# Attention mix of 80 tiles moved from the last pass into three neighbour passes

**Profiler page.** One profiled execution on the slowest core, in us unless ns is written; L12 is line 12 of the kernel. 1 busy time (PEld: TensorE's weight loads), 2 busy tenths in 40 slices (PEclk: granted clock), 3 DMA queues, 4 the chain that ended last, 5 costly groups with the idle time before them and its releaser, 6 DMA issues. The chain is left out here.

```text
span 2841.5 us, 46597 instructions
## 1 busy us (share of the span) xinstructions
PE 2572.4 (91%) x13418; PEld 2146.4 (76%) x13418; DVE 1735.1 (61%) x4108; ACT 1055.3 (37%) x2000; POOL 1159.1 (41%) x1423
## 2 busy tenths in 40 slices
PE   6999999999999999776999786999784999999998
PEld 5888888888888888654788664888663877877776
DVE  4555455554545454354555453555455999999996
ACT  2232323232332323232344332444234555555553
POOL 3343444334433534253222352222445655555551
PEclk9999999999999999888999897999896999999999
DMA  4222212321132112353777654777545344434431
GB/s 137 59 75 87 70 58 65 94 72 58 58 101 73 58 58 87 74 124 61 233 238 238 203 94 116 238 238 239 143 73 134 124 124 123 130 122 132 127 117 51
DMA packets 147022, 334.18 MB, mean 118 GB/s; under 512 B 61815, under 2 KB 61879, under 8 KB 144191
## 3 DMA queue, kind: packets, MB, share of 16 engines
q1 hardware_dynamic: 107264, 302.24, 35.1%
q0 software_dynamic: 39680, 31.02, 6.3%
HBM read 153.69 MB, written 179.25 MB: 117 GB/s over the span
## 5 line engine op out<-in xcount | busy, mean ns | idle before, releaser
L558 DVE SCALAR_TENSOR_TENSOR a_ztl<-a_ring,a_zb,a_zth 128x500 fp32r<-128x500 f32 x160 | 116.4, 738 | 348.6 <-ACT a_zth L471 348.6
L87 PE MATMUL l_pp<-w_self_h,l_hth 128*125 128x512 f32 x640 | 266.8, 417 | 0.4 <-DVE l_htl L870 0.3
L89 PE MATMUL a_ring<-a_xth,a_w_lo 128*128 128x500 f32 x640 | 254.3, 397 | 0.0
L87 PE MATMUL a_ring<-a_xth,a_w_hi 128*128 128x500 f32 x640 | 249.6, 390 | 4.2 <-issue 4.2
L89 PE MATMUL l_pp<-w_self_h,l_htl 128*125 128x512 f32 x640 | 253.3, 396 | 0.0
L88 PE MATMUL l_pp<-w_self_l,l_hth 128*125 128x512 f32 x640 | 252.8, 395 | 0.0
L88 PE MATMUL a_ring<-a_xtl,a_w_hi 128*128 128x500 f32 x640 | 249.3, 389 | 0.0
L875 DVE TENSOR_TENSOR l_pout<-l_pp,bias 125x512 f32<-125x512 f32 x160 | 110.7, 692 | 213.2 <-PE l_pp L89 213.2
L493 ACT ACTIVATE a_gz<-a_ring 125x256 f32<-125x256 f32 x320 | 122.1, 382 | 302.0 <-PE a_ring L89 301.8
L887 ACT ACTIVATE l_h<-l_pin,l_rnorm 125x512 f32<-125x512 f32 x160 | 115.8, 723 | 263.4 <-POOL l_rnorm L850 263.4
L848 POOL TENSOR_SCALAR l_floor<-l_ss 125x1 f32<-125x1 f32 x160 | 38.3, 239 | 393.8 <-DVE l_junk L862 393.8
(11 more groups left out here) (232 smaller groups left out, 7699.9 us busy)
## 6 DMA issues: line engine op xcount, KB each, us to landing
l_pin<-kept_p SPq DMA_DIRECT2D x80, 448.0 KB
kept_h<-l_h SPq DMA_DIRECT2D x80, 448.0 KB
kept_p<-l_pout SPq DMA_DIRECT2D x80, 448.0 KB
a_x<-in_x SPq DMA_DIRECT2D x20, 896.0 KB
kept_h<-a_xn SPq DMA_DIRECT2D x40, 448.0 KB
kept_p<-a_pout SPq DMA_DIRECT2D x40, 448.0 KB
kept_phi_q<-a_phq SPq DMA_DIRECT2D x40, 448.0 KB
d_pin<-kept_p SPq DMA_DIRECT2D x40, 448.0 KB
```

The costliest lines, as they stand in the source:

```text
L87: pe.matmul(out, a_hi, b_hi, start=first, stop=False)
L89: return pe.matmul(out, a_lo, b_hi, start=False, stop=last)
L558: dve.scalar_tensor_tensor(zt[1][:, m, :], ring[m][:, 0:GT], zb[:, i, m:m + 1], zt[0][:, m, :].bitcast(F32), ALU.add, ALU.subtract).then_i ...
```

**Starting point.**

| what | before |
|---|---|
| median of 3 runs | 2834.71 us |
| the profiled execution's own time | 2843.36 us |
| its span in the profile | 2841.5 us |
| TensorE matmul (PE) busy | 2572.4 us, 91% |
| VectorE (DVE) busy | 1735.1 us, 61% |
| ScalarE (ACT) busy | 1055.3 us, 37% |
| GpSimd (POOL) busy | 1159.1 us, 41% |
| mean granted TensorE clock | 0.959 of full speed |

**Task.**

```python
xn = layernorm(x)
# three graph layers on xn
h = xn
for l in range(3):
    h_neigh = segment_sum(h[src], dst) / deg
    r = relu(h @ W_self[l] + h_neigh @ W_neigh[l] + b[l])
    h = r / max(norm(r), 1e-12)
# attention mix on xn, 8 heads of 64, linear attention
phi_q, phi_k = sketch(xn @ Wq + bq), sketch(xn @ Wk + bk)
den = einsum('bhqr,bhr->bhq', phi_q, phi_k.sum(axis=2)) + 1e-6
mix = (einsum('bhqr,bhrd->bhqd', phi_q, kv) / den) @ Wp + bp
x = x + h + mix
# feed-forward with 8 experts, the best 2 of each row
x = x + ffn(layernorm(x))
```

**Patch.** The mix of all 80 tiles leaves pass d. The 20 groups are shared out over the three neighbour passes (28, 28 and 24 tiles), and each engine's program there alternates an edge tile's step with a mix tile's step. The mix adds x and stores the sum to a new DRAM tensor `xm`, which pass d loads in place of x. In the neighbour passes the loops are written out, and the ring of results `z` grows from 2 to 4; the normalised `qn` is made on ScalarE, in 8 instructions a tile, where VectorE made it in one. Pass d has a new order of steps: two PSUM banks where it had one, other distances between its stages, a ring of 16 tiles, and GpSimd makes `shift` and `x2`, which VectorE made.

```diff
-def build_neighbours(nc, k, arg, l, N, E):
+def build_neighbours(nc, k, arg, l, N, E, m_hi, m_lo):
...
+    Z = 4
+    g0, g1 = -(-G * l // 3), -(-G * (l + 1) // 3)
+    M = (g1 - g0) * J
...
+        def steps(edge_step, mix_step):
+
+            for t in range(-4, 0):
+                mix_step(t)
+            for s in range(-2, T):
+                edge_step(s)
+                mix_step(s + 3 if s >= -1 else 0)
+                if s == -2:
+                    mix_step(1)
+            for t in range(T + 3, M + 1):
+                mix_step(t)
...
+                    load_pair(sp, qin, k.phi_q, g0 + n // J + 1, jn - 1, q_in[jn // 2])
...
+                        load_pair(sp, xin, arg["x"], g0 + n // J + 1, jn - 1, x_in[jn // 2])
+                    store_pair(sp, k.xm, xm, g0 + n // J, jn - 1, xm_out[jn // 2])
...
+                    pool.tensor_tensor(weighted[:, n % 2, :], qin[:, jn, :], k.ksum[:, :], ALU.mult).then_inc(weighted_done, 1)
...
+                    act.activation(qt[0][:, n % 2, :], b_tq[n % 2][:, 0:C * PT], ACT.Copy).then_inc(tq_hi, 1)
...
+                    for i in range(H):
+                        part = slice(i * R, (i + 1) * R)
+                        mm = act.activation(qn[:, n % 2, part], qin[:, jn, part], ACT.Identity, scale=rden[:, n % 2, i:i + 1])
+                    mm.then_inc(qn_done, 1)
...
+                    act.activation(den_eps[:, :], den[:, :], ACT.Identity, bias=k.den_eps[0:PT, 0:1]).then_inc(eps_done, 1)
...
+                    for c in range(C):
+                        mm = pe.transpose(b_tq[n % 2][:, c * PT:(c + 1) * PT], qn[:, n % 2, c * P:(c + 1) * P], k.ident[0:PT, 0:PT])
+                    mm.then_inc(tq_full, 1)
...
+                    pe.matmul(b_mix[t % 2][0:PT, :], k.one[:, :], k.bp_split[:, :], start=True, stop=False)
+                    for c in range(C):
+                        part = slice(c * PT, (c + 1) * PT)
+                        mm = three(pe, b_mix[t % 2][0:PT, :], qt[0][:, t % 2, part], qt[1][:, t % 2, part], m_hi[:, c, :], m_lo[:, c, :], False, c == C - 1)
+                    mm.then_inc(mix_full, 1)
...
+                    dve.tensor_tensor(xm[:, jn, :], b_mix[n % 2][0:PT, :], xin[:, jn, :], ALU.add).then_inc(xm_done, 1)
...
+                    dve.tensor_reduce(den[:, :], weighted[:, m % 2, :].rearrange("p (h r) -> p h r", h=H), AX.X, ALU.add).then_inc(den_done, 1)
...
+                    dve.tensor_tensor(qt[1][:, n % 2, :], b_tq[n % 2][:, 0:C * PT], qt[0][:, n % 2, :].bitcast(F32), ALU.subtract).then_inc(tq_lo, 1)
...
+                    dve.reciprocal(rden[:, m % 2, :], den_eps[:, :]).then_inc(rden_done, 1)
...
-def build_pass_d(nc, k, arg, out, m_hi, m_lo, N, E):
+def build_pass_d(nc, k, arg, out, N, E):
...
-    U = 2 * J
+    U = 16
+    R8 = 2 * J
...
-        b_ty, b_tq, b_mix, b_ts, b_w1, b_w2 = (w.ps(n) for n in ("b_ty", "b_tq", "b_mix", "b_ts", "b_w1", "b_w2"))
+        b_ty, b_ts, b_w1, b_w2 = ([w.ps(f"{n}{i}") for i in range(2)] for n in ("b_ty", "b_ts", "b_w1", "b_w2"))
...
-            tile_steps(eng, body, -6, NT + U, NT // U, per=U)
+            tile_steps(eng, body, -3, NT + 12, NT // U, peeled=1, per=U)
...
+                    pool.tensor_tensor(product[:, :], mv[:, r, 0:1], rstd[:, r:r + 1], ALU.mult).then_inc(product_done, 1)
...
+                    pool.tensor_scalar(shift[:, r:r + 1], product[:, :], -1.0, None, ALU.mult).then_inc(shift_done, 1)
...
+                    pool.tensor_tensor(x2[:, j, :], xin[:, j % J, :], h[:, j % 2, :], ALU.add).then_inc(x2_done, 1)
...
-                    dve.tensor_tensor(x2[:, j, :], b_mix[0:PT, :], xh[:, j % 2, :], ALU.add).then_inc(x2_done, 1)
```

More of the change, by code:

```diff
@@ L654, in build_neighbours @@
         aggs = [w.sb(f"aggs{i}", [P, 2, C, PE1], F32R) for i in "hl"]
-        z = w.sb("z", [PT, 2, D])
+        z = w.sb("z", [PT, Z, D])
+        qin, xin, xm = (w.sb(n, [PT, J, D]) for n in ("qin", "xin", "xm"))
+        weighted, qn = w.sb("weighted", [PT, 2, D]), w.sb("qn", [PT, 2, D])
+        qt = [w.sb(f"qt{i}", [P, 2, C * PT], F32R) for i in "hl"]
+        den, den_eps, rden = w.sb("den", [PT, H]), w.sb("den_eps", [PT, H]), w.sb("rden", [PT, 2, H])
         pagg = [w.ps(f"pagg{i}") for i in range(2)]
         pz = [w.ps(f"pz{i}") for i in range(2)]
+        b_tq = [w.ps(f"b_tq{i}") for i in range(2)]
+        b_mix = [w.ps(f"b_mix{i}") for i in range(2)]
         gathered = [w.sem(f"gathered{i}") for i in range(T)]
@@ L662, in build_neighbours, with has @@
         block = w.block()
         def ok(n):
-            return not isinstance(n, int) or 0 <= n < T
-        def steps(eng, body):
-            tile_steps(eng, body, -J, T, T // J, 1)
+            return 0 <= n < T
+        def has(n):
+            return 0 <= n < M
+        def steps(edge_step, mix_step):
[8 more added lines that the diff above has]
+                mix_step(t)
@@ L670, in _, with edge, mix @@
         @block.sync
         def _(sp):
-            def body(s, j):
-                if ahead and isinstance(s, int) and s == 1:
+            def edge(s):
+                if ahead and s == 1:
                     ahead.load(sp)
-            steps(sp, body)
-            for r in range(2):
-                sp.wait_ge(z_out[r], 8 * T)
+            def mix(t):
+                n, jn = t + 2, (t + 2) % J
+                if has(n) and jn % 2 == 1 and has(n + J):
+                    sp.wait_ge(qn_done, n + 1)
+                    alone(sp, w.sp_waited)
+                    load_pair(sp, qin, k.phi_q, g0 + n // J + 1, jn - 1, q_in[jn // 2])
+                n, jn = t - 1, (t - 1) % J
+                if has(n) and jn % 2 == 1:
+                    sp.wait_ge(xm_done, n + 1)
+                    alone(sp, w.sp_waited)
+                    if has(n + J):
+                        load_pair(sp, xin, arg["x"], g0 + n // J + 1, jn - 1, x_in[jn // 2])
+                    store_pair(sp, k.xm, xm, g0 + n // J, jn - 1, xm_out[jn // 2])
@@ L679, in _ @@
+            for i in range(2):
+                load_pair(sp, qin, k.phi_q, g0, 2 * i, q_in[i])
+            for i in range(2):
+                load_pair(sp, xin, arg["x"], g0, 2 * i, x_in[i])
+            steps(edge, mix)
+            for r in range(Z):
+                sp.wait_ge(z_out[r], 16 * (T // Z))
+            for i in range(2):
+                sp.wait_ge(xm_out[i], 32 * (g1 - g0))
         @block.gpsimd
@@ L683, in gather, with edge, mix @@
                                         in_offset=bass.IndirectOffsetOnAxis(ap=k.src[:, n:n + 1], axis=0)).then_inc(gathered[n], 16)
-            def body(s, j):
+            def edge(s):
                 n = s + AHEAD + 2
-                if ok(n) and n >= AHEAD:
+                if ok(n):
                     gather(n)
[L689 to L695, removed]
+                if ok(s):
+                    pool.wait_ge(z_done, s + 1)
+                    pool.indirect_dma_start(out=k.ps[l][:, :], in_offset=None, in_=z[:, s % Z, :], compute_op=ALU.add,
+                                            out_offset=bass.IndirectOffsetOnAxis(ap=k.rows[:, s:s + 1], axis=0)).then_inc(z_out[s % Z], 16)
+            def mix(t):
+                n, jn = t + 4, (t + 4) % J
+                if has(n):
+                    pool.wait_ge(q_in[jn // 2], 32 * (n // J + 1))
+                    need(pool, den_done, n - 1)
+                    alone(pool, w.pool_waited)
+                    pool.tensor_tensor(weighted[:, n % 2, :], qin[:, jn, :], k.ksum[:, :], ALU.mult).then_inc(weighted_done, 1)
+                if t < 0:
+                    gather(t + 8)
+            for n in range(4):
                 gather(n)
-            for s in range(-2, T):
-                body(s, s % J)
+            steps(edge, mix)
         @block.scalar
         def _(act):
-            def body(s, j):
-                n, jn = s + 2, (j + 2) % J
+            def edge(s):
+                n = s + 2
                 if ok(n):
@@ L715, in body, with mix, edge @@
                     need(act, z_full, n - 1)
-                    act.activation(aggs[0][:, r, :, :], agg[:, r, :, :], ACT.Copy).then_inc(agg_hi, 1)
-                q = j % 2
+                    act.activation(aggs[0][:, n % 2, :, :], agg[:, n % 2, :, :], ACT.Copy).then_inc(agg_hi, 1)
                 if ok(s):
                     act.wait_ge(z_full, s + 1)
[L721 to L724, removed]
+                    need(act, z_out[s % Z], 16 * (s // Z))
+                    act.activation(z[:, s % Z, :], pz[s % 2][0:PT, :], ACT.Identity, scale=k.rdeg[:, s:s + 1]).then_inc(z_done, 1)
+            def mix(t):
+                n = t + 1
+                if has(n):
+                    act.wait_ge(tq_full, n + 1)
+                    need(act, mix_full, n - 1)
+                    act.activation(qt[0][:, n % 2, :], b_tq[n % 2][:, 0:C * PT], ACT.Copy).then_inc(tq_hi, 1)
+                n, jn = t + 2, (t + 2) % J
+                if has(n):
+                    act.wait_ge(rden_done, n + 1)
+                    need(act, tq_full, n - 1)
```

(185 more changed lines are left out.)

304 lines of the change are left out of this document (107 added, 197 removed).

**Forecast.** The prediction took VectorE, with TensorE just behind, to bound the last pass, and TensorE the mixed steps; the gain was TensorE's idle time filled. 2835 - 255 + 222 gave about 2802 us, stated as 2805, range 2740 to 2870 us.

**After the run.** The edit cost 1.2% of the run time.

| | before | after |
|---|---|---|
| median | 2834.85 us (4 runs) | 2867.57 us (4 runs) |
| profiled execution, its span | 2843.36 us, 2841.5 us | 2861.22 us, 2859.5 us |
| VectorE busy | 1735.1 us | 1621.1 us |
| ScalarE busy | 1055.3 us | 1213.9 us |

The ratio is 1.0119, with a 95% interval of 1.0088 to 1.015: the kernel became slower.

What follows compares the result with a forecast made beforehand.

Steps and rivals of the forecast that it cites:

- The mix's price on TensorE: A mix's matmuls and transposes cost TensorE about 3.4 us a tile, 272 us for 80 tiles, and none disappears.
- The mixed step: Neighbour passes: an edge tile with a mix beside it takes 7.7 us against 4.9, adding 168 us over 60 steps.
- The cost in the neighbour passes: Neighbour passes: mixes beside edge tiles and those left over add 222 us in all.
- The 20 mixes left over: Neighbour passes: mixes without an edge tile, 3.7 us each, 74 us, about 20 of it in idle fill at pass starts.
- The saving in the last pass: Last pass: four engines nearly level make 5.0 us a tile instead of 8.16, saving 255 us over 80 tiles.
- what was taken from VectorE: Last pass: VectorE loses three operations of about 0.68 us and four more, about 4 us of its 8 a tile.
- The strongest way to the other side: Last pass hangs on GpSimd and ScalarE at 5.6 us, mixed steps take 8.0: 2870 us; slower overall given 0.30.

**Why the prediction was wrong.**

The prediction was 2805 us and faster; the kernel took 2867.57 us, 1.2% slower than before. The main cause of the slowdown: in the reordered last pass the loads of the graph rows go out so late that ScalarE waits for them, 73.5 us within 360 us, in front of the work that TensorE's next product needs. A tile of that pass took 5.90 us where 5.0 were forecast. With each load issued four tiles earlier, into a ring of 8 tiles, and nothing else changed, the kernel took 2792 us, 0.983 of before; with that ring and the late issue it took 2868 us again.

- **The mix's price on TensorE, 3.4 us a tile, and none of it saved: right.** The mixed step takes 7.14 us with TensorE busy 100 us of 100; the forecast was 7.5 by TensorE and 7.7 with losses. The neighbour passes that share out 28 mixes take 13 us more than the one with 24, where they took 2 us more before the change; that is 2.7 to 3.2 us for a mix that has no edge tile beside it.
- **The cost in the neighbour passes, 222 us: somewhat too high.** It was 189 us. The whole difference is the mixed step: 60 steps at 7.14 us and not 7.7 are 34 us. Its sum put in 4.1 us of TensorE for an edge tile, read where the granted clock was 0.89; in the mixed steps the clock was 1.00, and 7.14 - 3.4 leaves 3.7 us. The work of the mix fills TensorE's idle time and the clock rises with it, from 0.81 to 0.95 in the first neighbour pass, which the forecast left out. How much of the 0.4 us is the clock was not measured apart. The 20 mixes left over came out as forecast, 189 - 60 x (7.14 - 4.9) = 55 us against 74 - 20.
- **The saving in the last pass, 255 us, from 5.0 us a tile: this is the step that failed.** It was 173 us, from 5.90 us a tile. The prediction said "Four engines nearly level, with in-order handoffs, should make 5.0 us a tile", and put the waits for loads at nothing without a reason. The engines' work does allow that: with the loads issued earlier a tile took 4.92 us. What was left out is the distance between the issue of a load and its first use. A load can go out when `h`, the last instruction that reads its slot, has been made. Before, that was two steps of 8.16 us ahead of the next reader, which in one step read from the trace began 15.9 us after the issue. The change puts `h` at the end of the step just ahead of the reader's, and makes the step shorter as well. On the mean of ScalarE's 30 waits in those 360 us the load now reaches its reader 4.1 us after the issue, and the reader is ready after 1.7. A smaller error lies beside it: what was taken from VectorE was worth 3.5 us a tile (637.63 - 360.81 us, for 80 tiles), not about 4. The sum counted the busy times, and never asked when a load could start.
- **The strongest way to the other side named the right time for the wrong reason.** It gave 2870 us, by a chain through GpSimd and ScalarE at 5.6 us a tile (205 us saved) and by mixed steps of 8.0 us (240 us added). That it hit 2867.57 is luck: 173 us were saved and 189 added, and the two misses, 32 and 51 us, go against each other. With that chain untouched and the loads issued earlier a tile took 4.92 us, so the chain did not set the 5.90.

Most of the account closes: the saving was 82 us short of the forecast (255 - 173) and earlier loads brought 71 us of it back (521 - 450 us for the pass). The other 11 us lie in the pass's start and end, since the steady part came to 4.92 us a tile; what they hold is open. How the 0.98 us a tile between 5.90 and 4.92 splits into the wait itself and TensorE's lower clock after it (0.92 granted against 0.99) was not measured apart.

**What to carry to other kernels.**

When steps are reordered, or made shorter, look again at every load: from the last reader of a ring's slot to the first reader of what comes into it, in time and not in tiles. Here the ring kept its 4 tiles, the step went from 8.16 towards 5 us, and the last reader moved to the end of the step; 8 KB more in each partition were worth 2.9% of the kernel (1.0119 to 0.9826). Where no engine is full, go through the in-order engine whose first wait is for a DMA and look at what stands behind it in its queue, even when another engine's wait is longer in the list: ScalarE's 73.5 us were the cause, and of GpSimd's 120.0 us 58 went by themselves when the loads were issued earlier.

**What the runs showed of the hardware.**

- A pair load of 500 KB (448 + 52 KB, two DMAs) that the reader waits for reaches it 3.5 to 4.6 us after its issue, 4.1 on the mean of 30 waits in the kernel after the change. In the kernel with `h` made earlier the load is issued about 1 us behind another of the same size, and there it took 5.2 to 6.5 us, 5.9 on the mean of 16 waits. That the other load is the reason was not tested. The reader there was ready 4.1 us after the issue on the mean, so with the shorter time most of its wait would be gone, by estimate. The Trainium skill (DMA: Bandwidth & Descriptors, Anatomy of one DMA) gives 2.0 us and the bytes at 436 GB/s for a DMA of GpSimd's path, by which one would estimate 3.2 us for 500 KB; these loads are issued by SyncE on another queue, and the traces show more.
- A wait of 2.5 us on an engine that is 65% busy (234 of 360 us) was not absorbed by the pipeline, though the stages stand one to eleven tiles apart. In one step read from the trace it went from ScalarE through VectorE and reached TensorE as 2.79 us, and the granted clock fell to 0.50 behind it.
- ScalarE's scaling of 64 elements takes 340 ns, so that eight for a tile make 2.7 us by their durations; as these overlap, they keep ScalarE busy for 2.0 us a tile (161.0 us for 80 tiles), three times VectorE's single 685 ns. GpSimd's product of 512 elements took 1614 ns beside gathers and scatters, where it had taken 1296 ns in the last pass.
